# Set-up of a transformer block on one core: variances, table load and normalising in other positions, first rows' high half first

### What is the reference?

```python
mod = (_silu(L0_c) @ L0_wmod).reshape(8, 6, 1, -1)
sa, ca, ga, sb, cb, gb = (mod[:, i] for i in range(6))
# ga, gb: magnitude at least 0.25, sign kept
h = _layernorm(x) * (1 + ca) + sa
x = x + ga * attention(h)      # 16 heads of 8; softmax over 256 keys; w_q, w_k, w_v, w_o
h = _layernorm(x) * (1 + cb) + sb
x = x + gb * moe(h)            # 8 experts, top 2, SwiGLU, and one shared expert
```

### What was edited?

On VectorE, the later tiles' variances move from position 10 to 7 of body -1, and reciprocal and shift from 14 to 10. On ScalarE, their square root moves from position 12 to 8, the load of the exponential's table from 13 to 12, and the normalising of batch 2 from the start of body 0 to position 13 of body -1. For batch 0, ScalarE writes the high half ahead of the full h, and TensorE's first product waits for that half alone; its third pass waits for the low half.

```diff
@@ -61,9 +61,9 @@
     CT_AT, CT_OUT_AT = 13, 13
     QK1_AT, HI1_AT, STACK1_AT = (7, 9, 11, 13), (7, 10, 11, 13), (8, 10, 12, 14)
     XNT1_AT, H1_AT, HL1_AT = 0, 2, 5
-    VAR1_AT, STD_AT, RSTD_AT = 10, 12, 14
+    VAR1_AT, STD_AT, RSTD_AT, XN_TWO_AT = 7, 8, 10, 13
     MODR_AT, MODR_OUT_AT, MOD1_AT, GUARD_AT = 4, 5, 6, 6
-    EXP_TABLE_AT = 13
+    EXP_TABLE_AT = 12
     MHI0_AT, MHI1_AT = 9, 0
 
     VARA_AT = 3
@@ -605,10 +605,9 @@
                 if at(b, 0):
                     act.wait_ge(mod_done, 2)
                 src = half_bank
-                act.activation(hf[par][:], src, ACT.Identity, bias=mod[:, 0, bass.ds(b, 1)],
-                             scale=mod1[:, 1, bass.ds(b, 1)]).then_inc(h_ready, 1)
-                act.activation(hh[par][:], src, ACT.Identity, bias=mod[:, 0, bass.ds(b, 1)],
-                             scale=mod1[:, 1, bass.ds(b, 1)]).then_inc(h_ready, 1)
+                for out in (hh, hf) if at(b, 0) else (hf, hh):
+                    act.activation(out[par][:], src, ACT.Identity, bias=mod[:, 0, bass.ds(b, 1)],
+                                 scale=mod1[:, 1, bass.ds(b, 1)]).then_inc(h_ready, 1)
 
             def hi_part(b, n):
 
@@ -691,7 +690,7 @@
             def body(b, par):
                 last = isinstance(b, int) and b == NB - 1
                 for i in range(SLOTS):
-                    if i == 0 and has(b, 2) and not early(b):
+                    if i == 0 and has(b, 2) and not early(b) and not at(b, 0):
                         normalise(b + 2)
                     if i == 11 and isinstance(b, int) and b == -2:
                         normalise(1)
@@ -719,6 +718,8 @@
                         act.wait_ge(mod_mm, 2)
                         act.activation(mod[:, 2:6, :], bank[T_BANK][:, 0:4 * NB].rearrange("p (a b) -> p a b", a=4),
                                        ACT.Identity).then_inc(mod_rest, 1)
+                    if early(b) and i == XN_TWO_AT:
+                        normalise(2)
                     if early(b) and i == EXP_TABLE_AT:
                         act.activation(sigc[:, 0:1], zcol[:], ACT.Exp)
                     if i == CT_OUT_AT and has(b, -1):
@@ -1167,10 +1168,12 @@
 
         @block.tensor
         def _(pe):
-            def product(out, hi, lo, rhi, rlo):
+            def product(out, hi, lo, rhi, rlo, low_half=None):
 
                 pe.matmul(out, hi, rhi, start=True, stop=False)
                 pe.matmul(out, lo, rhi, start=False, stop=False)
+                if low_half is not None:
+                    pe.wait_ge(hl_ready, low_half)
                 return pe.matmul(out, hi, rlo, start=False, stop=True)
 
             pe.wait_ge(silu_done, 1)
@@ -1200,7 +1203,11 @@
 
             def qk_step(b, par, n, k):
 
-                pe.wait_ge(hl_ready, b + 1)
+                first = at(b, 0) and n == 0 and k == 0
+                if first:
+                    pe.wait_ge(h_ready, 1)
+                else:
+                    pe.wait_ge(hl_ready, b + 1)
                 if k == 0 and not (isinstance(b, int) and b < 2):
                     pe.wait_ge(stage_ready, 4 * b + n)
                 if k == 0 and at(b, 1) and n >= 2:
@@ -1209,7 +1216,8 @@
                 g = 2 * half + k
                 wh = wrep[0][:, qk, J * g:J * g + J].rearrange("p h c d -> p (h c d)")
                 wl = wrep[1][:, qk, J * g:J * g + J].rearrange("p h c d -> p (h c d)")
-                last = product(a_bank(b, n)[:, k * S:(k + 1) * S], wh, wl, hh[par][:], hl[par][:])
+                last = product(a_bank(b, n)[:, k * S:(k + 1) * S], wh, wl, hh[par][:], hl[par][:],
+                               1 if first else None)
                 if k == 1:
                     last.then_inc(qk_mm, 1)
 
```

### What did one profiled run look like?

One profiled execution on the slowest core, in us unless ns is written; L12 is line 12 of the kernel. 1 busy time (PEld: TensorE's weight loads), 2 busy tenths in 40 slices (PEclk: granted clock), 3 DMA queues, 4 the chain that ended last, 5 costly groups with the idle time before them and its releaser, 6 DMA issues.

```text
span 337.7 us, 6312 instructions
## 1 busy us (share of the span) xinstructions
PE 307.0 (91%) x1884; PEld 222.8 (66%) x1884; DVE 284.0 (84%) x563; ACT 215.2 (64%) x403; POOL 206.5 (61%) x295
## 2 busy tenths in 40 slices
PE   1786998989999999989999999999999997999983
PEld 1655775867777776766776867766767664776751
DVE  6789787888888888888827799999789999999994
ACT  4635878787878888776765745555475842555451
POOL 2175557474756757478691377648975753766681
PEclk9969999999999999999999999999999997999999
DMA  6820000200000000000000422111223111231110
GB/s 174 292 98 3 5 4 3 66 2 4 4 2 5 2 2 2 1 4 3 3 3 0 105 72 78 34 62 62 62 67 89 44 56 57 58 75 62 67 59 31
DMA packets 9579, 15.39 MB, mean 46 GB/s; under 512 B 3112, under 2 KB 3888, under 8 KB 9424
## 3 DMA queue, kind: packets, MB, share of 16 engines
q1 hardware_dynamic: 9408, 14.80, 14.5%
q10 hardware_dynamic: 144, 0.26, 0.3%
HBM read 13.67 MB, written 1.12 MB: 44 GB/s over the span
## 4 chain that ended last, share of the span: by engine, by line
PE 44%; DVE 29%; issue 11%; POOL 8%; ACT 4%; DMA 1%; SPq 1%; DVEq 0%; ACTq 0%; POOLq 0%
PE bank L1266 8%; PE bank L1238 7%; PE bank L1172 5%; DVE M L886 5%; PE bank L1250 5%; PE bank L1174 5%; PE bank L1173 5%; DVE F L1090 4%; DVE F L1138 4%; DVE F L1098 4%; PE bank L1449 3%; POOL F L543 2%; POOL F L552 2%; DVE F L1101 2%; DVE F L1093 2%
## 5 line engine op out<-in xcount | busy, mean ns | idle before, releaser
L886 DVE TENSOR_REDUCE M<-bank 128x2 f32<-128x512 f32 x128 | 85.8, 683 | 19.9 <-PE bank L1238 19.1
L635 ACT ACTIVATE F<-bank 128x512 f32<-128x512 f32 x128 | 73.6, 598 | 10.5 <-PE bank L1250 8.8
L552 POOL TENSOR_TENSOR F<-F 128x512 f32<-128x512 f32 x35 | 46.2, 1321 | 54.2 <-DVE F L1138 40.7
L1238 PE MATMUL bank<-Kx,Qst 128*128 128x512 f32 x128 | 59.7, 469 | 6.9 <-DVE M L886 6.4
L751 ACT ACTIVATE F<-bank,b 128x512 f32<-128x512 f32 x36 | 24.8, 689 | 53.1 <-PE bank L1174 53.1
L1250 PE MATMUL bank<-Qst,Kx 128*128 128x256 f32 x256 | 51.8, 285 | 0.0
L1250 PEld LDWEIGHTS bank<-Qst,Kx 128*128 128x128 f32 x256 | 46.9, 189 | 5.7 <-ACT F L635 0.6
L543 POOL TENSOR_TENSOR F<-F,cwB 128x512 f32<-128x512 f32 x32 | 47.1, 1471 | 0.4 <-DVE F L1093 0.4
L462 POOL TENSOR_SCALAR Kx<-stage,cols 128x256 fp32r<-128x256 f32 x96 | 45.0, 486 | 0.0
L459 POOL TENSOR_TENSOR Qst<-stage,zcol 128x256 fp32r<-128x256 f32 x24 | 14.7, 611 | 44.5 <-DVE stage L869 44.5
L1449 PE MATMUL bank<-F,w 128*128 128x512 f32 x72 | 38.1, 613 | 2.7 <-POOL F L552 2.5
(11 more groups left out here) (147 smaller groups left out, 624.6 us busy)
## 6 DMA issues: line engine op xcount, KB each, us to landing
cwB<-cw_scratch SPq DMA_DIRECT2D x32, 256.0 KB, 3.1
F<-in_w SPq DMA_DIRECT2D x1, 2304.0 KB, 11.3
Qst<-mhl SPq DMA_DIRECT2D x64, 4.0 KB
xs<-in_x SPq DMA_DIRECT2D x3, 256.0 KB, 4.9
out_y<-ga_b SPq DMA_DIRECT2D x3, 256.0 KB, 3.4
w<-in_w SPq DMA_DIRECT2D x1, 576.0 KB, 12.2
ga_b<-ga_scratch SPq DMA_DIRECT2D x1, 512.0 KB, 4.8
xs<-in_x ACTq DMA_DIRECT2D x1, 256.0 KB, 3.9
```

The costliest lines, as they stand in the source:

```text
L552: pool.tensor_tensor(av[r], X[r], sg[r], ALU.mult).then_inc(a_ready, 1)
L635: act.activation(pt[i % PE_RING], bank[ST_BANK + i % 2][:], ACT.Exp, scale=SCALE)\
L886: dve.tensor_reduce(out=M[:, par, i % 2, 2 * (i // 2):2 * (i // 2) + 2], in_=bank[S_BANK + i % 2][:].rearrange("p (a k) -> p a k", a=2), a ...
L1238: pe.matmul(bank[S_BANK + i % 2][:], Qst[par][:, g, qt * P:(qt + 1) * P], Kx[:, par, 2 * pair:2 * pair + 2, :].rearrange("p a b -> p (a b) ...
```

### How fast was the old version?

| what | before |
|---|---|
| median of 3 runs | 339.8 us (339.66 to 340.01) |
| profiled execution: its time, its span | 339.47 us, 337.7 us |
| busy share of the span | PE 91%, DVE 84%, ACT 64%, POOL 61% |
| granted PE clock, mean of the span | 0.983 |
| granted PE clock, 8 to 14, 14 to 22, 22 to 28, 28 to 34 us | 1.00, 0.80, 0.69, 1.00 |
| PE busy in those stretches | 4.34 of 6, 6.26 of 8, 6.00 of 6, 3.13 of 6 us |
| DVE busy in those stretches | 3.98, 6.98, 5.03, 5.92 us |
| ACT busy in those stretches | 2.55, 5.02, 1.99, 4.23 us |

### What happened to the run time?

Faster: a run takes 0.55% less time than it did.

| what | before | after |
|---|---|---|
| median | 339.97 us (339.4 to 341.4, 7 runs) | 338.41 us (337.76 to 338.59, 7 runs) |
| ratio after to before | | 0.9945, 95% interval 0.9929 to 0.9961 |
| profiled execution: its time, its span | 339.47, 337.7 us | 338.50, 336.7 us |
| granted PE clock, mean of the span | 0.983 | 0.979 |
| PE busy, 28 to 34 us | 3.13 of 6 us | 4.47 of 6 us |

The kernel is faster by 1.56 us of median; the ratio and its interval say 1.9 us (1.3 to 2.4).

The account below looks back on a forecast made before the run. No single engine was taken to bound the set-up: waits pass through ScalarE, VectorE and TensorE, then mostly VectorE, then TensorE from about 36 us. Gains of 0.5 + 0.9 + 0.1 = 1.5 us gave 338.3 us, range 337.5 to 339.4.

Parts of the forecast that it names:

- ScalarE's moves: Before the first exponential: table load fills ScalarE's idle time, exponentials start some 2 us sooner, mostly to keep up; 0.1 us counted beyond.
- Variances: VectorE's chain, 27.75 to 28.79 us: their 1.04 us falls into a 0.97 us gap before 24.41; 0.1 stays, 0.9 us goes.
- The forecast's rival: Set-up: moved variances delay the maxima and the low halves feeding GpSimd; less than 0.2% gained; chance of within 0.2% 0.13.
- High half first: First rows on TensorE: two passes fill the low-half wait, third starts at 10.22 not 10.78 us; 0.5 of 0.56 us counted.
- Carried to the end: After the set-up: its 1.5 us gain stands ahead of stages that TensorE bounds, so should reach the kernel's end.
- The way to the other side: TensorE's clock, 14 to 28 us: shifted gaps prolong the slow stretch by about 3 us, ending about 341.3; chance of slower 0.07.

### Why was the prediction right, and which of its terms were not?

The forecast was 338.3 us from a sum of 1.5 us, with 0.80 for faster; measured were 338.41 us against 339.97 us, a ratio of 0.9945 (0.9929 to 0.9961). The main cause of the gain is that the later tiles' variances, 1.04 us of VectorE's time, left the maxima chain: the row maxima of batch 0's scores on VectorE, whose end ends the set-up. They went into a gap in which VectorE waited for TensorE. That took 1.02 us off the chain, and writing batch 0's high half first took off 0.34 us more, so that the last maximum came 1.36 us sooner. The first attend step (TensorE's product of batch 0's exponentials with its values) came 1.36 us sooner as well (38.65 to 37.29 us), because ScalarE's two moves, table load and batch 2's normalising, let it keep up. The lead was still 1.36 us at 206 us and at 227 us.

The sum came out well in part because its errors cancel: the high half gave 0.16 us less than forecast, the variances 0.12 us more, ScalarE's moves 0.1 us less. That the median lies 0.1 us from the forecast is luck beyond that, as single runs spread by 0.8 and 2.0 us.

**Variances, forecast 0.9 us.** Mechanism right, size a little low. They held VectorE for 1.04 us at their old place. At the new one the maximum behind them started 0.35 us sooner (24.41 to 24.06), no less than the lead that the first rows already had, so they cost nothing there. The maxima chain began 0.34 us sooner (18.00 to 17.66) and ended 1.36 us sooner, so 1.02 us is theirs; two kernels with the high half first, one without and one with the variances moved and both without ScalarE's moves, ended it 1.08 us apart. The forecast kept 0.1 us of them because 1.04 us is longer than the gap of 0.97 us; from the start of the two maxima ahead of the gap to the maximum behind it, the traces have 2.24 us before and 2.25 us with the variances inside. The forecast's rival, that the variances would delay the maxima and what feeds GpSimd, did not come: GpSimd ended the work for batch 0's keys at 35.35 us instead of 36.65.

**High half first, forecast 0.5 us.** Mechanism right, and at the head the size too. TensorE no longer waits for batch 0's low half (what the high half leaves of h, a subtraction on VectorE) before its first pass, only before its third. That one started at 10.22 instead of 10.78 us, 0.56 us sooner, but took 0.16 us longer until the next. Counted from the first transposes, which stand at 7.88 to 8.00 us, batch 0's scores began after 7.43 us in all five traces with the high half first and after 7.91 or 7.92 us in the three without, 0.49 us apart. In the pair of before and after, the trace began 0.10 us later (7.90 to 8.00), so the scores were only 0.39 us sooner.

What is left at the first attend step differs: 0.24 us in the whole change (37.53 us without it, 37.29 with it), 0.07 us alone (38.65 to 38.58) and 0.47 us with the variances but without ScalarE's moves (39.21 to 38.74). This goes with TensorE's clock, which was at 0.50 from 18 to 20 us on and rose to 1.00 at another moment in each trace: in the first two pairs it rose about 0.9 and 0.5 us later in the kernel with the high half first, in the third about 0.5 us sooner (estimates from the granted clock in windows of 0.4 us). When it rises late, a maximum waits for TensorE that did not before (0.23 us at 26.44 us with the high half first alone). Whether the edits or chance moved the clock's rise, these traces don't show.

**ScalarE's moves (table load and batch 2's normalising sooner), forecast "most of that is needed to keep up" and 0.1 us beyond.** That they are needed was right, the 0.1 us was not: from the transposes of batch 0's last maxima to the first attend step it took 5.10 us before and 5.11 us after. What the forecast left out is the price of their absence. With all of the change but these moves, that stretch was 6.35 us and the kernel took 0.9983 of before (0.9957 to 1.0008), and the first attend step, at 38.74 us, was even 0.09 us later than before the change; with the variances alone it was 0.56 us later. Only 0.35 us of the 1.24 us is the late start of the exponentials. The other 0.90 us is a wait of VectorE for GpSimd: ScalarE's lateness puts batch 2's low half, a subtraction with both operands in SBUF, behind GpSimd's subtraction of expert weights, which had started 0.25 us sooner, and the low half took 1.31 us instead of 0.42. With GpSimd's subtraction held until the low half was made, the low half took 0.42 us and the stretch 5.45 us. The whole change wins this race by 0.13 us (35.89 against 36.02 us), and holding GpSimd in it left the stretch at 5.10 us.

The Trainium skill, "SBUF — State Buffer", sections "Who interferes with whom" and "Summary: rules for kernel authors", states that a VectorE instruction with two SBUF inputs contends with a GpSimd instruction that reads SBUF, and that the second to issue is blocked until the first has finished. By that rule and the trace's times the low half would wait until 37.50 us and end by 37.92 us; the trace has 37.78 us and agrees to 0.14 us.

**Carried to the end.** The forecast had the lead carried to the end because TensorE bounds what follows. The lead was carried, to 0.01 us, through the attention and the first two blocks of experts, but that reason holds in part only: TensorE was busy 78.26 of 81 us from 200 to 281 us, yet in both kernels the chain of waits has no step of TensorE there and lies mostly on VectorE and GpSimd. The last stretch did not keep it in the profiled pair, which ended with 1.0 us: the last four products ran at half clock in the changed kernel (3.35 us), after a half-clock stretch near 283 us that only the kernel before had.

**The way to the other side.** The forecast named a longer half-clock stretch between 14 and 28 us, for a time of 341.3 us. It did not come: the granted clock was 0.80 and 0.70 in 14 to 22 and 22 to 28 us, against 0.80 and 0.69. The risk that the runs showed lay elsewhere, in VectorE's wait for GpSimd.

### What carries over to other kernels?

When a chain is shortened, look at which engine comes second at its end and move that one's work as well: here the variances alone gave a first attend step 0.56 us later than before the change, and the same edit with the table load and one normalising moved as well gave one 1.12 us sooner than before (38.65 to 37.53). Before placing a VectorE operation with two SBUF operands, look for a GpSimd operation that starts within some tenths of a microsecond of it; 0.13 us decided about 0.90 us here, and one semaphore wait on GpSimd takes the race out. Before reading a difference of some tenths between two traces, compare where the granted clock changed in each. Judge gains below 0.5% at fixed points of the traces as well as by the times.

### What did the runs show of the hardware that was not expected?

A low half of 128x256 elements took 0.42 us when it started 0.06 us ahead of GpSimd's subtraction and 1.31 to 1.33 us when it started 0.22 to 0.25 us behind it. In the first case it was GpSimd that took longer: 1.51 us instead of 1.28. The order holds in every trace. Batch 1's low half started 0.61 to 1.09 us behind GpSimd's subtraction in all eight and took anything from 0.46 to 0.94 us, but together with the two late ones of batch 2 all ten ended 0.27 to 0.29 us after GpSimd did. The other way round, in the four traces where GpSimd started second, it ended 1.14 or 1.15 us after the low half. So the second one finishes at a fixed time after the first, whenever it started. One such pair, VectorE and GpSimd, with GpSimd's end at 21.35 us and VectorE's at 21.63 us:

```profile
20.69 0.94 DVE L860 TENSOR_TENSOR hl<-hf,hh 128x256 fp32r<-128x256 f32 x1
```

```profile
20.08 1.27 POOL L447 TENSOR_TENSOR w13l<-F,w13h 128x512 fp32r<-128x512 f32 x1
```

TensorE's granted clock rose to 1.00 at different moments in kernels that do almost the same work at that time: it was full at 24.8 us in one, got there between 25.6 and 26.0 us in the kernel before, and was still 0.50 at 26.4 us in two others. The fall to 0.50 ahead of it stood sooner or later with it: by 18 us in the first, past 19 us in the last two. The Trainium skill, "TensorE: Matmul & The Clock Gate", Part 1, says that the moment of warm-up varies from run to run of one kernel; these profiles, one of each kernel, fit it but can't tell it from an effect of the edits.

Late in the kernel before, a pause of 1.93 us of TensorE was followed by 3 us at half clock, and in the changed kernel a pause of 2.69 us ahead of the last products by half clock to the end. A pause of 2.53 us at the same place of the kernel before left the clock at 1.00, and so did one of 1.89 us in the changed kernel near 279 us, so the length of the pause alone does not tell.
